# A gated cross-attention and top-2 expert kernel: the first expert blocks woven into the end of attention, with the block list made in two parts

## The chip, the cores and the metric

The kernel runs on one core of one Trainium2 chip. The metric is the device time of one execution in microseconds (us). Three runs of the kernel before gave 668.74, 669.03 and 669.3 us, median 669.03 us.

## What is computed

128 sequences of 64 tokens with 128 channels, 8192 tokens in all. The second half sends each token to 2 of 8 experts:

```python
x = x + tanh(g_xattn) * attention(layernorm(x), ctx, ctx)      # 16 heads of 8, rotary embedding, softmax over 64 keys
xt = layernorm(x)
top_v, top_i = top_k(xt @ gate_w.T + gate_b, 2)                # 8 experts, 2 per token
act = (xt @ w0[e].T + b0[e]) * silu(xt @ w1[e].T + b1[e])      # hidden size 256
x = x + tanh(g_ffn) * sum over the two e of softmax(top_v) * (act @ w2[e].T + b2[e])
```

On the inputs that the reference draws, the two choices of all tokens give the 8 experts 1401, 1266, 4381, 1471, 3562, 2468, 1370 and 465 rows, 16384 together. After the first 48 of the 64 tiles of 128 tokens it is 1055, 948, 3253, 1060, 2766, 1845, 1049 and 312.

## The kernel before, in words

Each engine has a program of its own, written out by hand, and they meet through semaphores.

**Attention.** `steps` runs one function `step(ii, k)` on each engine for steps s = -3 to 81. Step s handles a different tile in each stage of a pipeline: queries and keys in step t+1 to t+3 of tile t, scores in t+6 (PE L521, DVE L982 and L989), transposed probabilities in t+7, output projection in t+9, the second norm in t+11 (ACT L729 writes `routed`), gate logits in t+12, the two best experts in t+13, and each four tiles the places of their rows in `rows_by_expert` (PE L627 to L632, DVE L1027 to L1070). In step t+18 POOL sends the rows of tile t to their places with two indirect DMAs (L812). `routed` and `place_i` are rings of 8 tiles, so ACT L729 waits for the DMAs of tile t-8. A loop of `LAP` = 8 steps per iteration makes the steady part. The last 12 steps have less and less work: PE has nothing after step 77, POOL scatters up to step 81.

**The list.** After its last step DVE turns the counts of rows per expert into a list of 136 blocks of 128 rows (L1076 to L1117). A block belongs to one expert; its word holds the place of its rows, its expert, and one bit that says if its expert differs from that of the block 8 before it. Blocks go through 8 slots of `rows` and `wall` in SBUF, so a block whose expert is that of 8 blocks before finds its weights (`wall`, 900 values per partition) in place, and the DMA of them is not sent.

**SP.** The SyncE queue issues loads of x and context, moves rotated keys to their block-diagonal place (L406, 8 DMAs per two tiles), writes pad rows behind each expert's rows (L442), and then waits for the list and for every scatter (L445 to L449). After that `load_blocks` issues for each block one DMA of its rows (L457) and one of its weights (L460, conditional). From block 8 on it first waits until the slot is free: `weight_done` of 8 blocks before for the rows, `yb_done` of 8 blocks before for the weights.

**The blocks.** `block_steps` runs 136 blocks with 3 steps of drain. A block is transposed (PE L644, ACT L752), goes through both hidden products (PE L667), silu (ACT L760), the product of the two (DVE L1137), the output product (PE L653), its bias (DVE L1146) and its weight (ACT L766), and POOL L885 sends it to `results_by_slot`. DVE L1127 copies the block's home index as soon as its rows are transposed; from block 8 on it waits for the landing of the result of 8 blocks before. After the last block the results are read back, added in pairs to x and stored (L470 to L492).

Of the kernel before, what the change touches and what calls it, by code (L numbers as in the profile page):

```python
# [38 lines left out]
NOWHERE = 2 * TOKENS  # L39

# [5 lines left out]
LAP = 8  # L46
FIRST = 2
FILL = 2 * LAP + FIRST
# [3 lines left out]
BLOCK_DRAIN = 3  # L52
WALL = 2 * H + 2 * D + D + 4
# [22 lines left out]
def steps(engine, step):  # L76

    for k in range(NORM1, FILL):
        step(0, k)
    with engine.Fori(FILL // LAP, T // LAP - 1) as ii:  # L80
        for k in range(FIRST, LAP + FIRST):
            step(ii, k)
    for k in range(FIRST, LAP + SCATTER):
        step(T // LAP - 1, k)


def block_steps(engine, lap):

    lap(0, 8)
    with engine.Fori(1, BLOCKS // 8) as ii:  # L90
        lap(ii, 8)
# [3 lines left out]
def block(ii, k, lag):  # L95

    return 8 * ii + (k - lag)

# [6 lines left out]
def flamingo_block(nc, a, out):  # L105
    with ExitStack() as ctx:
# [7 lines left out]
        rows_dram = nc.dram_tensor("rows_by_expert", [E * REGION + P, ROW], F32, kind="Internal").ap()  # L114
        wall_dram = nc.dram_tensor("weights_by_expert", [E * P, WALL], F32, kind="Internal").ap()
# [62 lines left out]
        routed = sb("routed", [P, 8, 2, ROW])  # L178
# [14 lines left out]
        place_i = sb("place_i", [P, 8, 2], I32)  # L193
# [12 lines left out]
        blk_iota = sb("blk_iota", [P, BLOCKS])  # L206
        passed = sb("passed", [P, BLOCKS, E])
        passed_n = sb("passed_n", [P, BLOCKS, E])
        blk_e = sb("blk_e", [P, BLOCKS])
        blk_first = sb("blk_first", [P, BLOCKS])  # L210
        blk_live = sb("blk_live", [P, BLOCKS])
        blk_rel = sb("blk_rel", [P, BLOCKS])
        blk_row = sb("blk_row", [P, BLOCKS])
        blk_em = sb("blk_em", [P, BLOCKS])
        blk_row_i = sb("blk_row_i", [P, BLOCKS], I32)
        blk_new = sb("blk_new", [P, BLOCKS])
        blk_code = sb("blk_code", [P, BLOCKS])
# [94 lines left out]
        scat = [sem(f"scattered{i}") for i in range(8)]  # L312
# [3 lines left out]
        pad_ready = sem("pad_ready")  # L316
        r_in = [sem(f"rows_in{i}") for i in range(8)]
# [51 lines left out]
        def _(sp):  # L369
# [15 lines left out]
            def load_x(ii, k):  # L385
                t = tile(ii, k, 0)
                if not isinstance(ii, int) or ii > 0:
                    sp.wait_ge(bn1, t - LAP + 1)
                sp.dma_start(x[:, t, :], xd[bass.ts(t, P), :]).then_inc(x_in[k], 16)

            def load_ctx(ii, k):
                t = tile(ii, k, 0)
                if runs(ii, k, 4):
# [3 lines left out]
            def place_keys(ii, k):  # L397

                if k % 2 == 0 and runs(ii, k, 6):
                    n = LAP // 2 * ii + (k - 6) // 2  # L400
                    r = (k - 6) // 2 % 2
                    sp.wait_ge(k_rot_ready, n + 1)
                    if runs(ii, k, 10):
# [5 lines left out]
            for k in range(LAP):  # L409
# [3 lines left out]
            for k in range(LAP):  # L413
# [3 lines left out]
                place_keys(0, k)  # L417
            for part in range(3):
                load_expert(0, part)
            with sp.Fori(1, E - 1) as ii:  # L420
                for k in range(LAP):
# [4 lines left out]
            for k in range(LAP):  # L426
# [3 lines left out]
            for k in range(0, 6, 2):  # L430
                place_keys(E, k)
# [4 lines left out]
            sp.wait_ge(b_cols_done, 1)  # L436
            sp.dma_start(wall_dram.rearrange("(e p) c -> p e c", p=P)[:, :, 2 * H + 3 * D:WALL],
                         b01_cols[:].rearrange("p (e c) -> p e c", c=4)).then_inc(w_in2, 16)
# [772 lines left out]
```

## Time and profile before

| | us |
|---|---|
| median of 3 runs | 669.03 |
| the profiled execution's own time | 670.23 |
| its span, first to last instruction | 668.4 |
| PE busy | 546.5 (82%) |
| DVE busy | 492.6 (74%) |
| POOL busy | 449.9 (67%) |
| ACT busy | 441.7 (66%) |
| mean granted TensorE clock, as a share of full speed | 0.928 |

Busy time counts work only; register, branch, semaphore and DMA-issuing instructions are left out. The span cut in 40 slices shows two dense stretches of PE with a hole between them and a tail behind: attention, blocks, and the adding up of results.

### The profile page before, as it was taken

The page shows a single profiled execution, that of the slowest core. Times are in us where ns is not written, and L with a number is a line of the kernel's source. Part 1 is how long each engine was busy: PE and PEld are TensorE (multiplying, and loading weights), DVE is VectorE, ACT ScalarE, POOL GpSimd, SP SyncE. Part 2 cuts the span into 40 slices and gives each one's busy share as a digit, 9 for nine tenths or more (in the row PEclk, how much of TensorE's full clock was granted, in tenths as well). Part 3 has the DMA queues.
Part 4 walks back from the last instruction along what each step waited for, and adds up shares of the span by engine and source line. Part 5 has one row for each costly group of instructions (what it writes and reads, how often), then busy time and mean ns, then how long its engine had stood idle before and what let it go on. Part 6 is the DMA issues. An engine that isn't in the chain of part 4 may idle for free.

```text
span 668.4 us, 23340 instructions
## 1 busy us (share of the span) xinstructions
PE 546.5 (82%) x6379; PEld 448.3 (67%) x6379; DVE 492.6 (74%) x1863; ACT 441.7 (66%) x1215; POOL 449.9 (67%) x643
## 2 busy tenths in 40 slices
PE   1789999999999999999999301999999999999300
PEld 0456777677677777777766201988999999999300
DVE  6478999999999999999998360555666566656332
ACT  1477888888888888888888200666777677776200
POOL 5542457887888888788887764456666666657465
PEclk9899999999999999999999555899999999999755
DMA  3221212323213232121111023897348837589399
GB/s 100 66 66 51 70 51 64 90 64 84 71 61 86 64 86 66 57 75 55 47 41 41 32 64 99 273 318 255 91 116 292 292 93 223 175 289 306 134 326 316
DMA packets 81050, 86.11 MB, mean 129 GB/s; under 512 B 15932, under 2 KB 65503, under 8 KB 81008
## 3 DMA queue, kind: packets, MB, share of 16 engines
q1 hardware_dynamic: 72304, 68.59, 33.9%
q0 software_dynamic: 8448, 16.93, 7.2%
q8 instruction: 21, 0.34, 0.2%
q14 instruction: 21, 0.17, 0.1%
q10 hardware_dynamic: 256, 0.07, 0.1%
HBM read 92.80 MB, written 25.91 MB: 178 GB/s over the span
## 4 chain that ended last, share of the span: by engine, by line
PE 47%; issue 11%; POOL 10%; DMA 10%; DVE 10%; SPq 7%; ACT 3%; ACTq 1%; DVEq 1%; POOLq 0%
PE ps L667 14%; PE ps L653 7%; PE ps L535 5%; PE ps L595 5%; POOL rows_by_expert L812 4%; PE ps L521 4%; DMA k_bd<-results_by_slot 3%; PE ps L579 3%; DMA rows<-rows_by_expert 3%; DMA rows_by_expert<-routed,place_i 2%; SPq L406 2%; DVE peak L982 2%; PE ps L644 2%; PE ps L568 2%; POOL rstd L832 1%
## 5 line engine op out<-in xcount | busy, mean ns | idle before, releaser
L885 POOL DMA_INDIRECT results_by_slot<-yw,home_i x136 | 133.7, 983 | 84.2 <-DVE home_i L1127 66.9
L812 POOL DMA_INDIRECT rows_by_expert<-routed,place_i x128 | 126.9, 992 | 36.9 <-issue 33.2
L667 PE MATMUL ps<-rows_t,wall 128*128 128x128 f32 x1088 | 145.5, 277 | 0.0
L667 PEld LDWEIGHTS ps<-rows_t,wall 128*128 128x128 f32 x1088 | 134.3, 194 | 0.0
L1137 DVE SCALAR_TENSOR_TENSOR act_t<-ps,wall,silu 128x128 f32<-128x128 f32 x272 | 82.9, 346 | 69.6 <-ACT silu L760 65.2
L760 ACT ACTIVATE silu<-ps,wall 128x128 f32<-128x128 f32 x272 | 85.2, 364 | 55.0 <-PE ps L667 54.9
L535 PEld LDWEIGHTS ps<-ident,probs 128*128 128x128 f32 x512 | 54.6, 141 | 56.3 <-issue 37.5
L698 ACT COPY probs_t<-ps 128x512 f32<-128x512 f32 x128 | 68.9, 589 | 30.6 <-PE ps L535 30.5
L653 PE MATMUL ps<-wall,act_t 128*128 128x128 f32 x544 | 84.1, 277 | 1.4 <-DVE act_t L1137 1.4
L982 DVE TENSOR_REDUCE peak<-ps 128x16 f32<-128x1024 f32 x64 | 77.6, 1213 | 5.4 <-PE ps L521 5.2
L989 DVE TENSOR_TENSOR probs<-ps,peak 128x1024 f32<-128x1024 f32 x64 | 78.4, 1224 | 0.2
L521 PE MATMUL ps<-k_bd,q_rot 64*64 64x512 f32 x512 | 70.6, 621 | 9.2 <-DMA k_bd<-k_rot 4.5
L595 PE MATMUL ps<-turned,kq_by_dim 128*128 128x256 f32 x256 | 73.1, 409 | 2.1 <-ACT turned L702 1.4
L736 ACT ACTIVATE probs<-probs 128x512 f32<-128x512 f32 x128 | 72.9, 617 | 0.7 <-DVE probs L989 0.4
L653 PEld LDWEIGHTS ps<-wall,act_t 128*128 128x128 f32 x544 | 71.9, 192 | 2.1 <-DVE act_t L1137 1.8
L535 PE MATMUL ps<-ident,probs 128*128 128x128 f32 x512 | 70.3, 280 | 3.6 <-ACT probs L736 3.4
L644 PE MATMUL ps<-ident,rows 128*128 128x128 f32 x136 | 38.6, 284 | 30.5 <-DMA rows<-rows_by_expert 30.3
L752 ACT COPY rows_t<-ps 128x128 f32<-128x128 f32 x136 | 35.8, 263 | 31.9 <-PE ps L644 31.8
L766 ACT ACTIVATE yw<-y_sb,weight 128x128 f32<-128x128 f32 x136 | 54.3, 399 | 2.0 <-DVE y_sb L1146 2.0
L702 ACT COPY turned<-ps 128x512 f32<-128x512 f32 x75 | 45.1, 601 | 13.4 <-PE ps L549 9.7
L595 PEld LDWEIGHTS ps<-turned,kq_by_dim 128*128 128x128 f32 x256 | 44.0, 191 | 12.2 <-issue 1.4
L961 DVE TENSOR_TENSOR rope_mul<-ps,by_dim 128x512 f32<-128x512 f32 x64 | 44.1, 689 | 10.4 <-PE ps L595 8.3
(135 smaller groups left out, 1056.9 us busy)
## 6 DMA issues: line engine op xcount, KB each, us to landing
wall<-weights_by_expert SPq DMA_DIRECT2D x136, 450.0 KB
rows<-rows_by_expert SPq DMA_DIRECT2D x136, 65.0 KB
k_bd<-results_by_slot SPq DMA_DIRECT2D x16, 512.0 KB, 5.0
x_sb<-in_x SPq DMA_DIRECT2D x64, 64.0 KB, 2.3
ctx_in<-in_ctx SPq DMA_DIRECT2D x64, 64.0 KB
k_bd<-k_rot SPq DMA_DIRECT2D x256, 16.0 KB
out<-x_sb SPq DMA_DIRECT2D x16, 256.0 KB, 4.4
results_by_slot<-yw,home_i POOLq DMA_INDIRECT x136
```

What stands on the lines that cost most here:

```text
L521: last = nc.tensor.matmul(score_ps[64 * b:64 * b + 64, u, :], q_rot[rows_u, n, 2 * h + b, :], k_bd[rows_u, n, :, P * h + 64 * b:P * h + 64 ...
L535: last = nc.tensor.transpose(pt_ps[:, u, j * P:(j + 1) * P], probs[:, r, u, 2 * j:2 * j + 2, :].rearrange("p h k -> p (h k)"), ident[:])
L595: last = nc.tensor.matmul(proj_ps[:, 256 * turn:256 * turn + 256], w[:, turn, :], turned[:, r:r + 2, src, :], start=True, stop=True)
L653: last = nc.tensor.matmul(ps[:, 6 + r, 0:D], act_t[:, r, c, :], wall[:, q, 2 * H + c * D:2 * H + (c + 1) * D], start=(c == 0), stop=(c == 1))
L667: last = nc.tensor.matmul(ps[:, 2 * r + w, c * P:(c + 1) * P], wall[:, q, w * H + c * P:w * H + (c + 1) * P], rows_t[:, r, :], start=True, ...
L736: nc.scalar.activation(v, v, ACT.Exp, scale=SCALE).then_inc(exp_done, 1)
L760: nc.scalar.activation(silu[:, r, c, :], ps[:, 2 * r + 1, c * P:(c + 1) * P], ACT.Silu, bias=wall[:, (k - HIDDEN) % 8, WALL - 2 + c:WALL - ...
L812: nc.gpsimd.indirect_dma_start(out=rows_dram, out_offset=bass.IndirectOffsetOnAxis(ap=place_i[:, r, slot:slot + 1], axis=0), in_=routed[:, ...
L885: nc.gpsimd.indirect_dma_start(out=result_dram, out_offset=bass.IndirectOffsetOnAxis(ap=home_i[:, r, :], axis=0), in_=yw[:, r, :], in_offs ...
L982: nc.vector.tensor_reduce(peak[:, r], v, AX.X, ALU.max).then_inc(peak_done, 1)
L989: nc.vector.tensor_tensor(probs[:, r], v, peak[:, r].unsqueeze(3).to_broadcast([P, 2, 8, S]), ALU.subtract).then_inc(shifted, 1)
L1137: last = nc.vector.scalar_tensor_tensor(act_t[:, r, c, :], ps[:, 2 * r, c * P:(c + 1) * P], wall[:, (k - GLU) % 8, WALL - 4 + c:WALL - 3 + c],
```

## The change

The list is made in two parts. Once 48 tiles are placed (step 61), DVE lists blocks 0 to 87 from the full blocks of 128 rows that each expert has by then (`list_words`, part 0). After the last attention step it lists blocks 88 to 135 from the rest (part 1). In the new form one partition makes the word of one block, and SP sends the words to DRAM and back into one partition (`send_words`, `fetch_words`). SP sends the first words, fetches them, and loads the weights of blocks 0 to 7 between the last three placements of keys; the rows of blocks 0 to 7 follow as soon as the rows of 48 tiles have landed. Blocks 0 to 7 are issued in `steps`, two after each of the steps 78 to 81, on every engine; they use PSUM bank 4 for the transposed rows and bank 5 for the result. `routed` and `place_i` become rings of 16 tiles, and `LAP` is 16 (SP's own loops keep 8). Writing the pad rows moves between laps of `load_blocks`. Every block's transpose now waits for the copy of the block before it, not of two before.

```diff
+EARLY_TILES = 48
+EARLY = 88
-LAP = 8
+LAP = 16
+LOAD_LAP = 8
 FIRST = 2
-FILL = 2 * LAP + FIRST
+FILL = LAP + FIRST
+WOVEN = 1
@@ steps and block_steps
     for k in range(FIRST, LAP + SCATTER):
         step(T // LAP - 1, k)
+        if k >= LAP + SCATTER - 4:
+            for n in range(2 * (k - LAP - SCATTER + 4), 2 * (k - LAP - SCATTER + 5)):
+                block_step(n // 8, n % 8)
 def block_steps(engine, lap):
-    lap(0, 8)
-    with engine.Fori(1, BLOCKS // 8) as ii:
+    with engine.Fori(WOVEN, BLOCKS // 8) as ii:
         lap(ii, 8)
@@
+def rows_bank(ii, k):
+    return 4 if woven(ii) else 4 + k % 2
+def result_bank(ii, r):
+    return 5 if woven(ii) else 6 + r
@@ rings
-        routed = sb("routed", [P, 8, 2, ROW])
+        routed = sb("routed", [P, 16, 2, ROW])
-        place_i = sb("place_i", [P, 8, 2], I32)
+        place_i = sb("place_i", [P, 16, 2], I32)
-        scat = [sem(f"scattered{i}") for i in range(8)]
+        scat = [sem(f"scattered{i}") for i in range(16)]
@@ SP, behind the last loads of context
-            for k in range(0, 6, 2):
-                place_keys(E, k)
+            def send_words(part, first, count):
+                sp.wait_ge(list_ready, part + 1)
+                sp.dma_start(words_dram[first:first + count, :], blk_word[0:count, part:part + 1]).then_inc(words_in, 16)
+            def fetch_words(part, first, count):
+                sp.wait_ge(words_in, 32 * part + 16)
+                sp.dma_start(blk_words[:, first:first + count],
+                             words_dram[first:first + count, :].rearrange("b a -> a b")).then_inc(words_in, 16)
+            send_words(0, 0, EARLY)
+            place_keys(E, 0)
+            fetch_words(0, 0, EARLY)
+            place_keys(E, 2)
+            sp.wait_ge(words_in, 32)
+            sp.wait_ge(w_in2, 48 * E + 16)
+            first = listed(mybir.EngineType.SP, blk_words, 0, 8, 16 * E * REGION + 15,
...
+            for k in range(3):
+                sp.dma_start(wall[:, k, :], wall_dram[bass.ds(first[k] // 2 % 8 * P, P), :]).then_inc(wall_in[k], 16)
+            place_keys(E, 4)
+            for k in range(3, 8):
+                sp.dma_start(wall[:, k, :], wall_dram[bass.ds(first[k] // 2 % 8 * P, P), :]).then_inc(wall_in[k], 16)
@@
-            sp.wait_ge(pad_ready, 1)
-            for quad in (0, 4):
-                for at in listed(mybir.EngineType.SP, pad_i, quad, 4, (E - 1) * REGION + TOKENS):
-                    sp.dma_start(rows_dram[bass.ds(at, P), :], pad_rows[:]).then_inc(pads, 16)
-            sp.wait_ge(list_ready, 1)
-            sp.wait_ge(w_in2, 48 * E + 16)
-            for q in scat:
-                sp.wait_ge(q, 32 * T // 8)
-            sp.wait_ge(pads, 16 * (E + 1))
-            load_blocks(0, False)
-            with sp.Fori(1, BLOCKS // 8) as lap:
+            for q in range(16):
+                sp.wait_ge(scat[q], 32 * ((EARLY_TILES - 1 - q) // 16 + 1))
+            for k in range(8):
+                sp.dma_start(rows[:, k, :], rows_dram[bass.ds(first[k] // 16, P), :]).then_inc(r_in[k], 16)
+            for lap in range(1, WOVEN + 1):
+                load_blocks(lap, True)
+            sp.wait_ge(pad_ready, 1)
+            load_pads(0)
+            load_blocks(WOVEN + 1, True)
+            load_pads(4)
+            load_blocks(WOVEN + 2, True)
+            send_words(1, EARLY, BLOCKS - EARLY)
+            load_blocks(WOVEN + 3, True)
+            fetch_words(1, EARLY, BLOCKS - EARLY)
+            with sp.Fori(WOVEN + 4, EARLY // 8) as lap:
+                load_blocks(lap, True)
+            sp.wait_ge(words_in, 64)
+            for q in scat:
+                sp.wait_ge(q, 32 * T // 16)
+            sp.wait_ge(pads, 16 * (E + 1))
+            with sp.Fori(EARLY // 8, BLOCKS // 8) as lap:
                 load_blocks(lap, True)
@@ PE
-                    if block_runs(ii, k, ROWS_T + 2):
-                        pe.wait_ge(rt_ready, j - 1)
+                    if block_runs(ii, k, ROWS_T + 1):
+                        pe.wait_ge(rt_ready, j)
...
+                    if block_runs(ii, k, RESULT + 1) and woven(ii):
+                        pe.wait_ge(yb_done, j)
+                    elif block_runs(ii, k, RESULT + 2):
                         pe.wait_ge(yb_done, j - 1)
@@ ACT L729
-                    if runs(ii, k, XN2 + 8):
-                        act.wait_ge(scat[q], 32 * rounds(ii, k, XN2, 8))
+                    if runs(ii, k, XN2 + 16):
+                        act.wait_ge(scat[q], free)
@@ DVE, count_blocks (edges marks_full in part 0) and list_words
+                nc.vector.tensor_tensor(over[:], fill[:].unsqueeze(2).to_broadcast([P, E, T]),
+                                        edges[:].unsqueeze(1).to_broadcast([P, E, T]), ALU.is_gt).then_inc(lst, 1)
...
+                nc.vector.tensor_reduce(counts[:], over[:], AX.X, ALU.add).then_inc(lst, 1)
...
+                for back in range(2):
+                    nc.vector.tensor_scalar(passed[:, back, :], src[:], blk_at[:, back:back + 1], None,
+                                            ALU.is_le).then_inc(lst, 1)
...
+                nc.vector.tensor_tensor(blk_new[:], blk_em[:, 0:1], blk_em[:, 1:2], ALU.not_equal).then_inc(lst, 1)
...
+                nc.vector.tensor_tensor(blk_new[:], blk_new[:], lap_first[:], ALU.max).then_inc(lst, 1)
@@ DVE, at the end of the step that places tiles 44 to 47
+                    if isinstance(ii, int) and 4 * g + 4 == EARLY_TILES:
+                        dve.wait_ge(base_s, g + 1)
+                        list_words(count_blocks(0, marks_full, full), full, full, None, 0)
@@ DVE, behind the last step and the woven blocks
+            nc.vector.tensor_copy(pad_i[:], base[:]).then_inc(pad_ready, 1)
+            n = count_blocks(lst_early, marks, blocks_of)
+            nc.vector.tensor_scalar(taken[:], start_e[:], -1.0, float(EARLY), ALU.mult, ALU.add).then_inc(lst, 1)
...
+            list_words(n + 6, left, weight_e, taken[:, 0:1], 1)
```

## Rows read from the trace of the kernel before

**Rows 1.** The profile page, span in 40 slices: PE busy and granted clock.

```profile
PE   1789999999999999999999301999999999999300
PEclk9899999999999999999999555899999999999755
```

**Rows 2.** Busy time by stretches (PE, PEld, DVE, ACT, POOL), then PEclk, DMA share, GB/s.

```profile
200.00:300.00 100.00, 97.42 (x1361) 71.93 (x1358) 97.18 (x326) 83.79 (x193) 82.87 (x132) 1.00 0.26 73
```

**Rows 3.** Timeline, end of attention to first block: start, us, engine, line, operation [idle before].

```profile
399.79 1.04 POOL L812 DMA_INDIRECT rows_by_expert<-routed,place_i  x1 [0.82 <-POOL routed L866]
...
408.72 0.96 POOL L812 DMA_INDIRECT rows_by_expert<-routed,place_i  x1 [0.30 <-issue]
...
413.82 0.48 PE L644 MATMUL ps<-ident,rows 128*128 128x128 f32 x1 [25.20 <-DMA rows<-rows_by_expert]
```

**Rows 4.** Timeline of DVE, the list after attention.

```profile
389.63 0.15 DVE L1077 TENSOR_TENSOR fill<-base,bases 128x8 f32<-128x8 f32 x1
...
391.48 0.15 DVE L1091 COPY ends_b<-ends 128x1 f32<-128x1 f32 x1
...
392.35 1.29 DVE L1097 TENSOR_TENSOR passed<-blk_iota,ends_b 128x1088 f32<-128x1088 f32 x1
```

**Rows 5.** Timeline of POOL, one wait that the ring of 8 causes.

```profile
360.72 0.20 POOL L828 TENSOR_TENSOR neg_mean<-mv,minus_one 128x4 f32<-128x4 f32 x1 [0.92 <-DVE mv L1059]
```

**Rows 6.** DMA issues: count, KB each, us to landing; then SP's pad rows in time.

```profile
wall<-weights_by_expert SPq DMA_DIRECT2D x136, 450.0 KB
...
rows_by_expert<-routed,place_i POOLq DMA_INDIRECT x128, 2.4
391.52 5.44 SPq L442 DMA_DIRECT2D rows_by_expert<-pad_rows  x8
```

**Rows 7.** Timeline of DVE L1127, blocks 0, 5, 25, 31, 85, 86 and 135.

```profile
414.33 0.15 DVE L1127 CAST home_i<-rows 128x1 int32<-128x1 f32 x1 [14.83 <-PE ps L644]
...
425.58 0.14 DVE L1127 CAST home_i<-rows 128x1 int32<-128x1 f32 x1
...
456.69 0.14 DVE L1127 CAST home_i<-rows 128x1 int32<-128x1 f32 x1
...
467.36 0.15 DVE L1127 CAST home_i<-rows 128x1 int32<-128x1 f32 x1
...
545.55 0.14 DVE L1127 CAST home_i<-rows 128x1 int32<-128x1 f32 x1
...
547.00 0.14 DVE L1127 CAST home_i<-rows 128x1 int32<-128x1 f32 x1
...
620.84 0.14 DVE L1127 CAST home_i<-rows 128x1 int32<-128x1 f32 x1
```

**Rows 8.** SP's queue: lap of blocks 32 to 39, lap of 56 to 63, last block.

```profile
462.34 0.34 SPq L457 DMA_DIRECT2D rows<-rows_by_expert  x1
463.23 0.08 SPq L460 DMA_DIRECT2D wall<-weights_by_expert  x1
...
473.43 0.34 SPq L457 DMA_DIRECT2D rows<-rows_by_expert  x1
...
496.63 0.34 SPq L457 DMA_DIRECT2D rows<-rows_by_expert  x1
497.51 0.33 SPq L460 DMA_DIRECT2D wall<-weights_by_expert  x1
...
509.60 0.34 SPq L457 DMA_DIRECT2D rows<-rows_by_expert  x1
...
615.04 0.33 SPq L457 DMA_DIRECT2D rows<-rows_by_expert  x1
```

**Rows 9.** Stretches of 6 us among the blocks, columns as in the second group.

```profile
476.00:482.00 6.00, 6.00 (x57) 6.00 (x56) 3.89 (x22) 4.49 (x17) 3.93 (x4) 1.00 0.33 92
...
524.00:530.00 6.00, 5.19 (x47) 5.00 (x46) 3.57 (x19) 4.20 (x16) 3.93 (x4) 1.00 0.99 320
...
566.00:572.00 6.00, 6.00 (x55) 5.96 (x55) 4.03 (x21) 4.39 (x17) 3.93 (x4) 1.00 1.05 404
```

More of the change, by code:

```diff
@@ L73, in groups, with steps @@
     return (k - lag) % 4 == 0 and runs(ii, k, lag)
-def steps(engine, step):
+def steps(engine, step, block_step):
     for k in range(NORM1, FILL):
@@ L412, in _ @@
                     load_ctx(0, k)
-            for k in range(LAP):
+            for k in range(LOAD_LAP):
                 if k >= 4:
@@ L420, in _ @@
             with sp.Fori(1, E - 1) as ii:
-                for k in range(LAP):
+                for k in range(LOAD_LAP):
                     load_ctx(ii, k)
@@ L425, in _ @@
                     load_expert(ii, k)
-            for k in range(LAP):
+            for k in range(LOAD_LAP):
                 load_ctx(E - 1, k)
@@ new lines, in _ @@
+            send_words(0, 0, EARLY)
[5 more added lines that the diff above has]
+            first = listed(mybir.EngineType.SP, blk_words, 0, 8, 16 * E * REGION + 15,
+                           "the list is made from counts of rows on the chip, 128 to a block, clamped to the last expert")
+            for k in range(3):
+                sp.dma_start(wall[:, k, :], wall_dram[bass.ds(first[k] // 2 % 8 * P, P), :]).then_inc(wall_in[k], 16)
@@ L461, in load_blocks, with load_pads @@
                                  cond=code[k] % 2).then_inc(wall_in[k], 16)
-            load_blocks(0, False)
-            with sp.Fori(1, BLOCKS // 8) as lap:
+            for q in range(16):
+                sp.wait_ge(scat[q], 32 * ((EARLY_TILES - 1 - q) // 16 + 1))
+            for k in range(8):
+                sp.dma_start(rows[:, k, :], rows_dram[bass.ds(first[k] // 16, P), :]).then_inc(r_in[k], 16)
+            def load_pads(quad):
+                for at in listed(mybir.EngineType.SP, pad_i, quad, 4, (E - 1) * REGION + TOKENS,
+                                 "each is a region's start plus the number of rows in it, at most one per token"):
+                    sp.dma_start(rows_dram[bass.ds(at, P), :], pad_rows[:]).then_inc(pads, 16)
+            for lap in range(1, WOVEN + 1):
[15 more added lines that the diff above has]
+            with sp.Fori(EARLY // 8, BLOCKS // 8) as lap:
                 load_blocks(lap, True)
@@ L634, in step @@
                     last.then_inc(misc_done, 1)
-            steps(pe, step)
             def block_step(ii, k):
@@ L674, in lap @@
                     block_step(ii, k)
+            steps(pe, step, block_step)
             block_steps(pe, lap)
@@ L741, in step @@
                     nc.scalar.activation(odds[:], gap[:], ACT.Exp).then_inc(odds_s, 1)
-            steps(act, step)
             def block_step(ii, k):
@@ L771, in lap @@
                     block_step(ii, k)
+            steps(act, step, block_step)
             block_steps(act, lap)
@@ L873, in step @@
                     norms(ii, k)
-            steps(pool, step)
             def block_step(ii, k):
@@ L892, in lap @@
                     block_step(ii, k)
+            steps(pool, step, block_step)
             block_steps(pool, lap)
```

205 lines of the change are left out of this document (121 added, 84 removed).

## The prediction

> **What bounds the kernel now.** I read the 40 slices first. PE is at 9 tenths from slice 4 to 22, nearly idle for three slices, at 9 again for twelve, and then nothing; its granted clock falls to half (1.2 GHz) in the hole [rows 1]. So there are four parts: attention, a hole, blocks, a tail. The stretches say what each is bound by. In attention PE, DVE and POOL are all near full: in 100 us PE is busy 97.4, DVE 97.2, POOL 82.9 and POOL also sits about 0.3 us between two scatters [rows 2, 3]. The timeline of the hole shows PE's first block matmul at 413.82 after 25.2 us idle, so its last attention matmul ended at 388.6 [rows 3]. What fills it is POOL: the last 8 scatters start from 399.79 to 408.72, 1.28 us apart, and land 2.4 us after issue [rows 3, 6]. In the blocks PE is again the pace: from block 31 to 135 (467.36 to 620.84) 104 blocks take 153.5 us, 1.476 each, where an undisturbed one takes 1.45 (547.00 - 545.55 for one pair; most of the 135 gaps are so) [rows 7]. All figures below are in this profiled execution: 670.23 us, 1.2 above the median of 669.03. I work out by how much block 135's home copy moves from 620.84, since the tail behind it (drain, reading back, storing) is untouched, and take that off both.
>
> **Attention: the first list, +3.6.** DVE lists in step 61, in the dense part. Its price, from the list of before: fill, comparison and sum up to 391.48, less one copy of 0.2, is 1.65 us; three hops take 392.35 - 391.48 = 0.87; then come seven rounds of small instructions at 0.29 (the price of a hop), 2.0. Sum 4.5 us [rows 4]. The old wide instructions (1.29 each) shrink because a partition now makes one word. DVE has 2.8% slack there [rows 2], so nothing hides it: bounds 0 and 4.5, I take all. Queued behind it on DVE are the scores and rope products of step 62, for which PE and POOL wait. Ring of 16: ACT no longer waits for the scatter of 8 tiles before; what this gives back on POOL's path is the 0.92 us in which POOL waited for the statistics behind it [rows 5]. Net +3.6. The longer loop body changes no instruction count; I cost it at 0, bounds -1 and +1.
>
> **SP between the keys, 0.** One send and one fetch of words, 8 loads of weights (450 KiB each, 3.7 MB in all) and a load of values are put around the last three key placements, and move ahead of them. SP waits for the list before the third-last placement, which PE needs only three steps later; DVE, which makes PE's scores possible, has itself been held for as long. Cost if the cover fails: about the same 4.5 again.
>
> **Woven blocks, 14.5 earlier at block 11.** PE has nothing after 388.6 + 3.6 = 392.2, so block 0 starts there, 21.6 before 413.82. This lead isn't kept. POOL does all in order: pairs of tiles 60 and 61, result of block 0, pair of 62, results 1 and 2, pair of 63, results 3 and 4. Block j's home copy (from 8 on) waits for the landing of result j - 8. Result 1 is the 8th DMA: 408.7 + 2.4 + 3.6 = 414.7, block 9. Result 3 is the 12th: 399.79 + 11 x 1.28 = 413.8, landed with the delay at 419.8: block 11 [rows 3, 6]. Before, block 11 was at 425.58 + 6 x 1.45 = 434.3 [rows 7]. DVE's second list (4.5 and three more rounds, 5.7 us) stands behind woven block 7 and stalls PE too, from about 405 to 411, but ends before 414.7: hidden under POOL's scatters; without that cover it would cost up to 5.7. PE is idle or half idle from about 405 to 420, so its clock will be at half when the blocks resume. Before, blocks 0 to 5 took 11.25 us where 7.25 would do [rows 7]; that is 4.0, of which I charge 2.7, since pipes are full. By PE alone block 135 would then come at 419.8 + 2.7 + 124 x 1.45 = 602.3, **18.5 us earlier**.
>
> **What takes the place: weights are sent more often.** This is the step on which I stake the forecast. Weights are sent when the expert differs from 8 blocks before. Before, each expert's blocks lie together: 64 of the 136 were sent; the queue shows a sent one as 0.33 us and a skipped one as 0.08 [rows 8]. The counts of rows after 48 tiles give full blocks 8, 7, 25, 8, 21, 14, 8, 2; the first 88 of these need 52 sendings. What is left is 3, 3, 10, 4, 7, 6, 6, 4 blocks and 5 empty ones: 45 of those 48 differ from 8 before. Together 97, that is 33 more. Blocks 83 to 101 and 104 to 134 send all.
> SP's price: a lap of 8 that sends all takes 509.60 - 496.63 = 12.97, one that sends none 473.43 - 462.34 = 11.09 [rows 8]; 1.386 a block and 0.235 for a sending. (Check: blocks 32 to 135 before, 103 x 1.386 + 40 x 0.235 = 152.2; measured 615.04 - 462.34 = 152.7 [rows 8].) After, SP can free the slot of block 15 only when block 7 has its bias, about 416; then come half the pad rows, 5.44 / 2 and 0.6 of loads of values [rows 6], and the head of a lap, 0.9, so the rows of block 16 go out at about 420.6. From there 119 x 1.386 + 81 x 0.235 + 3.3 (second half of the pads) + 2 (words, more waits, my estimate, bounds 1 and 4) = 189.3, so rows of block 135 are issued at 609.9. A home copy came 5.8 us after its rows' issue at the end of before [rows 7, 8], 2 at least. So **615.7 by SP**.
> The DMAs' price: a block with weights moves 450 KiB of them [rows 6], 65 of rows (128 x 130 values) and 64 of results (128 x 128), 593 kB. With the DMA share at its top, stretches moved 320 to 404 GB/s [rows 9]: 1.85 to 1.47 us a block, against PE's 1.45. Without weights it is 0.33 x 1.45 = 0.48 [rows 9]. Rows of block 88 go out at 420.6 + 72 x 1.386 + 36 x 0.235 + 5.3 = 534.2, its home copy is at 537.2, and then 45 blocks at x and 3 x 0.48 follow: at 1.47 it ends at 604.8 (SP binds), at 1.78 at 618.7, at 1.85 at 621.9. 1.78 is what a stretch of before really took once its lead was gone: blocks 25 to 31, 10.67 us for 6 [rows 7]. Most of a long run is past its start, where I expect it faster. I take 617.3, between SP's 615.7 and 618.7: **3.5 us earlier**.
> The Trainium skill, page "DMA: Bandwidth & Descriptors", section Specifications, puts what HBM gives one core at about 358 GB/s. By that a block with weights would be an estimate of 1.66 us and SP would bind, at 615.7. The row of 404 GB/s [rows 9] is above it, so here the measurement decides and the page only lies inside the bounds.
>
> **Sum.** Attention +3.6, hole -18.5 with that and the clock in it, sendings and pads +15.0: -3.5. Profiled 666.7, median **665.5 us**.
>
> **Rivals.** (1) *Slower: DMA-bound blocks.* The long run of sendings goes at the rate of the slow stretch for all its length, and blocks 39 to 54, sixteen sendings in a row with SP only some 3 us ahead of PE, lose 3 more. It decides at x = (620.84 - 537.2 - 1.4) / 45 = 1.83 us, or at 1.76 with the loss before it. At 1.85 and 3 it gives 624.9: 673. For: 1.78 in the rows, 320 GB/s at a full share [rows 7, 9]. Against: 404 GB/s in another stretch. (2) *PE-bound.* If the lead of up to 8 slots hides the sendings, 18.5 come through: 650.5. Against: SP's own sum, for which the check holds. (3) *The gain is eaten exactly*: SP's 2 us turn to 4 and x is 1.78: within 0.2%, 669. (4) *It doesn't do what it says*: if the woven blocks wait for rows that SP loads late, they run beside nothing, and the sendings and the list remain: 675 or more. The scatters of the 48th tile are in POOL's step 65, thirteen steps before the woven blocks, so this is unlikely.
>
> **Chances.** 0.2% (1.3 us) is about what a measurement of this kernel can tell from no change. Forecast case, 659 to 667.7: 0.46. Rival 2, with gains beyond that: 0.08. Within 0.2%: 0.14. Rival 1: 0.29. Rival 4: 0.03. Faster 0.54, same 0.14, slower 0.32. The range of 8 in 10 leaves out rival 2 below and rival 4 and the worst of 1 above: 658.5 to 675. The forecast case alone: 659 to 667.7.
>
> **What would show it.** The step with L961 of step 62 comes 4 to 5 us late; PE's first block at about 390 to 393; a stall of PE of about 6 us behind block 7; block 11's home copy near 420; granted clock at half once more between 400 and 425; 97 sendings of 136 at 0.33 us, and q1's 68.6 MB up by about 15; DMA share near full from about 530 on with PE waiting for rows or weights, home copies 1.6 to 1.8 apart. It is wrong if PE is near full from 540 to 600 (rival 2), if the home copies there are over 1.83 apart (rival 1), or if the order of waits behind block 7 is another.

## The result, and the profile after

| | before | after |
|---|---|---|
| median, us (20 runs each) | 669.21 | 672.2 |
| lowest and highest run | 667.96, 672.95 | 669.18, 676.68 |
| the profiled execution | 670.23 | 674.85 |
| PE busy in it | 546.5 | 563.7 |
| bytes on q1 in it | 68.59 MB | 83.80 MB |

The ratio is 1.0043, 95% interval [1.003, 1.0056]: **slower by 0.4%**, where 665.5 and 0.5% faster were forecast. The profiled execution of the changed kernel is 2.65 us above its median, so for the main figures below I also give a second profile: that of the kernel of the experiments in which only POOL's laps 1 to 8 are written out (`e9_unroll_alone`), whose instructions up to the woven blocks are the same. It was profiled at 670.38 us and has a median of 670.91.

The slices of the page show where the hole went. [Rows 1] had three slices almost empty; now they are half full, and the blocks begin at slice 23.

```profile
PE   1789999999899999999789655799999999999300
PEclk9989999999899999999889768799999999999755
```

A second, smaller dip stands at slice 19, inside attention (19 x 16.8 = 320 us). The timeline of DVE and PE shows what it is. The first list starts at 328.02 and the next instruction behind it at 332.53, 4.5 us later. The peak of the next scores comes 9.94 us after the one before it, where it was 5.67 us in the kernel before, and PE waited 3.45 us for DVE. The first three lines are of the kernel before (scores of steps 61, 62 and 69, 38.3 us from the first to the last). The other lines are of the changed one, where steps 61 to 69 take 47.5 us.

```profile
322.41 1.22 DVE L982 TENSOR_REDUCE peak<-ps 128x16 f32<-128x1024 f32 x1
...
328.08 1.21 DVE L982 TENSOR_REDUCE peak<-ps 128x16 f32<-128x1024 f32 x1
...
360.72 1.23 DVE L982 TENSOR_REDUCE peak<-ps 128x16 f32<-128x1024 f32 x1
```

```profile
323.20 1.22 DVE L1118 TENSOR_REDUCE peak<-ps 128x16 f32<-128x1024 f32 x1
...
328.02 0.18 DVE L1032 TENSOR_TENSOR fill<-base,bases 128x8 f32<-128x8 f32 x1
...
332.45 0.16 DVE L1080 SCALAR_TENSOR_TENSOR blk_word<-blk_row,blk_code 128x1 int32<-128x1 f32 x1
332.53 0.69 DVE L1097 TENSOR_TENSOR rope_mul<-ps,by_dim 128x512 f32<-128x512 f32 x1
333.14 1.22 DVE L1118 TENSOR_REDUCE peak<-ps 128x16 f32<-128x1024 f32 x1
...
370.66 1.19 DVE L1118 TENSOR_REDUCE peak<-ps 128x16 f32<-128x1024 f32 x1
```

The timeline of SP's queue and of PE tells what came behind the list. SP sends the words at 332.64, and only then may it place the keys of the next two tiles; one of those issues took 3.51 us. PE's scores of two steps later wait 1.88 us for these keys.

```profile
332.64 0.37 SPq L469 DMA_DIRECT2D block_words<-blk_word  x1
333.47 0.52 SPq L439 DMA_DIRECT2D k_bd<-k_rot  x1
334.05 3.51 SPq L439 DMA_DIRECT2D k_bd<-k_rot  x1
...
341.40 0.45 SPq L474 DMA_DIRECT2D blk_words<-block_words  x1
```

```profile
333.28 2.07 PE L663 MATMUL ps<-turned,kq_by_dim 128*128 128x256 f32 x4 [3.45 <-DVE rope_mul L1097]
344.47 1.09 PE L589 MATMUL ps<-k_bd,q_rot 64*64 64x512 f32 x8 [1.88 <-DMA k_bd<-k_rot]
```

The stretches of 4 us (columns as in [rows 2]) add the third part: behind each of the two waits PE worked at a granted clock of 0.50 to 0.63, so at 1.2 GHz for part of the stretch, where all of it was at 2.4 GHz before.

```profile
330.00:334.00 4.00, 0.72 (x2) 0.64 (x3) 3.69 (x22) 1.69 (x5) 0.70 (x1) 0.74 0.02 2
334.00:338.00 4.00, 4.00 (x18) 2.27 (x16) 3.61 (x13) 1.15 (x2) 2.88 (x7) 0.50 0.17 39
...
342.00:346.00 4.00, 2.12 (x18) 1.25 (x17) 1.95 (x8) 2.05 (x5) 2.49 (x4) 0.94 0.16 43
346.00:350.00 4.00, 4.00 (x54) 3.41 (x53) 3.15 (x10) 2.14 (x5) 1.57 (x3) 0.63 0.33 100
```

The home copies of blocks 0, 7 to 11, 88 and 135 answer to [rows 7]. Blocks 8 to 11 wait for results that have to land, 11.2 us together. The rows of the chain that ended last give the landings as 3.65 and 4.8 us, where the scatters of before took 2.4 [rows 6].

```profile
396.90 0.15 DVE L1218 CAST home_i<-rows 128x1 int32<-128x1 f32 x1
...
413.09 0.15 DVE L1218 CAST home_i<-rows 128x1 int32<-128x1 f32 x1
418.59 0.15 DVE L1218 CAST home_i<-rows 128x1 int32<-128x1 f32 x1 [4.34 <-DMA results_by_slot<-yw,home_i]
420.92 0.15 DVE L1218 CAST home_i<-rows 128x1 int32<-128x1 f32 x1 [1.33 <-DMA results_by_slot<-yw,home_i]
423.57 0.15 DVE L1218 CAST home_i<-rows 128x1 int32<-128x1 f32 x1 [1.61 <-DMA results_by_slot<-yw,home_i]
428.56 0.15 DVE L1218 CAST home_i<-rows 128x1 int32<-128x1 f32 x1 [3.94 <-DMA results_by_slot<-yw,home_i]
...
548.06 0.14 DVE L1218 CAST home_i<-rows 128x1 int32<-128x1 f32 x1
...
625.48 0.15 DVE L1218 CAST home_i<-rows 128x1 int32<-128x1 f32 x1
```

```profile
419.83 3.65 DMA results_by_slot<-yw,home_i
423.66 4.80 DMA results_by_slot<-yw,home_i
```

In SP's queue the rows of blocks 16, 88 and 135 go out at:

```profile
426.21 0.35 SPq L500 DMA_DIRECT2D rows<-rows_by_expert  x1
...
542.61 0.33 SPq L500 DMA_DIRECT2D rows<-rows_by_expert  x1
...
618.17 0.33 SPq L500 DMA_DIRECT2D rows<-rows_by_expert  x1
```

And the stretch in which nearly every block sends its weights:

```profile
560.00:620.00 60.00, 57.12 (x478) 54.36 (x477) 35.54 (x183) 40.34 (x148) 36.12 (x37) 1.00 0.99 343
```

So the lead of 5.7 us that block 11 had (428.56 against 434.2) was gone by block 135: 625.48 against 620.84 in [rows 7].

### The profile page after: what moved, and what is told of

Same layout as the page of the kernel before. It is cut to its first block, busy times and chain, and to the rows that moved or that the text cites. A ratio compares the mean times of both kernels' runs of the same rounds, so it can differ in the third digit from the quotient of the medians.

```text
span 672.8 us, 22971 instructions
## 1 busy us (share of the span) xinstructions
PE 563.7 (84%) x6379; PEld 459.6 (68%) x6379; DVE 492.3 (73%) x1895; ACT 442.8 (66%) x1215; POOL 449.1 (67%) x644
## 3 DMA queue, kind: packets, MB, share of 16 engines
q1 hardware_dynamic: 77223, 83.80, 40.3%
## 4 chain that ended last, share of the span: by engine, by line
PE 51%; DMA 14%; issue 9%; DVE 9%; SPq 8%; POOL 5%; ACT 2%; ACTq 1%; DVEq 1%; POOLq 0%
PE ps L742 9%; PE ps L603 7%; PE ps L663 7%; PE ps L589 7%; DMA rows<-rows_by_expert 7%; PE ps L725 5%; PE ps L647 4%; SPq L439 3%; DMA k_bd<-results_by_slot 3%; DMA results_by_slot<-yw,home_i 3%; PE ps L636 3%; POOL rows_by_expert L891 2%; PE ps L714 2%; DVE peak L1118 2%; SPq L503 2%
## 5 line engine op out<-in xcount | busy, mean ns | idle before, releaser
L742 PE MATMUL ps<-rows_t,wall 128*128 128x128 f32 x1088 | 147.8, 280 | 0.0
L742 PEld LDWEIGHTS ps<-rows_t,wall 128*128 128x128 f32 x1088 | 136.4, 197 | 0.1
L725 PE MATMUL ps<-wall,act_t 128*128 128x128 f32 x544 | 87.6, 284 | 11.9 <-DVE act_t L1228 11.8
L603 PEld LDWEIGHTS ps<-ident,probs 128*128 128x128 f32 x512 | 56.7, 144 | 55.2 <-issue 30.6
L663 PE MATMUL ps<-turned,kq_by_dim 128*128 128x256 f32 x256 | 74.9, 417 | 5.7 <-DVE rope_mul L1097 3.5
L603 PE MATMUL ps<-ident,probs 128*128 128x128 f32 x512 | 72.7, 286 | 1.4 <-ACT probs L813 1.2
L784 ACT COPY v_bd<-ps 64x128 f32<-64x128 f32 x128 | 34.5, 269 | 21.3 <-PE ps L647 19.1
L714 PE MATMUL ps<-ident,rows 128*128 128x128 f32 x136 | 40.2, 295 | 6.4 <-DMA rows<-rows_by_expert 5.3
```

What stands on the lines that cost most here:

```text
L603: last = nc.tensor.transpose(pt_ps[:, u, j * P:(j + 1) * P], probs[:, r, u, 2 * j:2 * j + 2, :].rearrange("p h k -> p (h k)"), ident[:])
L663: last = nc.tensor.matmul(proj_ps[:, 256 * turn:256 * turn + 256], w[:, turn, :], turned[:, r:r + 2, src, :], start=True, stop=True)
L725: last = nc.tensor.matmul(ps[:, result_bank(ii, r), 0:D], act_t[:, r, c, :], wall[:, q, 2 * H + c * D:2 * H + (c + 1) * D], start=(c == 0) ...
L742: last = nc.tensor.matmul(ps[:, 2 * r + w, c * P:(c + 1) * P], wall[:, q, w * H + c * P:w * H + (c + 1) * P], rows_t[:, r, :], start=True, ...
```

## The experiments

Each experiment ran beside further runs of the kernel before, and its ratio is to those. Their median was 669.21 to 669.68 us from one group of runs to another, so a difference between two medians below can be off by half a microsecond.

My theory (A) after this profile: the loss has two parts. In attention the list costs 4.5 us and what stands behind it on SP as much again; in the blocks the 33 added sendings cost what the woven blocks gain. The rival (B) for the first part: the delay of the keys is hidden behind DVE's own, and what exceeds the list's price has another source, such as the loop of 16 steps. For the second part the question is whether the sendings are the price at all, and then whether it is their issuing or their bytes.

### Keys ahead of the words

```diff
-            send_words(0, 0, EARLY)
             place_keys(E, 0)
+            send_words(0, 0, EARLY)
```

> The third-last placement of keys (pair of tiles 58 and 59) goes out before SP waits for the first list, nothing else. Theory A (attention lost 10 us after the change: 4.5 for the list on DVE, some 5 because SP held these keys behind the list and its words, and PE's clock fell twice): the scores of tile 58 no longer wait for keys, attention ends 4 to 5 us earlier than in the changed kernel, time 667 to 668.5. Theory B (all of the 10 us follows from DVE's stall and the clock): within 1 us of the changed kernel, 671 to 673.

Measured: 670.51 us (11 runs), ratio 1.0018 [1.0007, 1.0029]; 1.7 us less than the changed kernel, and still slower than the kernel before. From the scores of step 61 to those of step 69 attention took 43.7 us; the changed kernel took 47.5 in its profile, but 45.3 in that of `e9_unroll_alone`, and before it was 38.3. The wait of PE for keys is gone; that of 3.5 us for DVE is not. So the keys behind the list cost 1.6 to 3.8 us from one execution to another. That is less than A had it and more than B.

```profile
322.94 1.22 DVE L1118 TENSOR_REDUCE peak<-ps 128x16 f32<-128x1024 f32 x1
...
366.63 1.19 DVE L1118 TENSOR_REDUCE peak<-ps 128x16 f32<-128x1024 f32 x1
```

### The loop of 16 and the longer rings alone

```diff
@@ before
-LAP = 8
+LAP = 16
-        routed = sb("routed", [P, 8, 2, ROW])
+        routed = sb("routed", [P, 16, 2, ROW])
-        place_i = sb("place_i", [P, 8, 2], I32)
+        place_i = sb("place_i", [P, 16, 2], I32)
```

> The kernel before with the rings of 16 and loops of 16 steps alone; no early list, nothing woven. Theory A: ACT's waits for scatters go, POOL's end of attention comes about 1 to 3 us earlier, time 666 to 668.5. Rival: the longer loop body costs a pause at its repetition (one step of 9.3 us was seen at step 34) and eats it: 669 to 671.

Measured: 668.93 us (12 runs), ratio 0.9993 [0.998, 1.0007]. Steps 61 to 69 took 37.8 us. The timeline shows one step of 8.93 us where the loop of 16 first repeats, in which PE and DVE wait for nothing that the profile shows (4.03 us on DVE in the changed kernel); but the time is unchanged. The longer loop and the rings show as no part of the loss, and as none of a gain.

```profile
173.13 1.22 DVE L984 TENSOR_REDUCE peak<-ps 128x16 f32<-128x1024 f32 x1
...
182.06 1.21 DVE L984 TENSOR_REDUCE peak<-ps 128x16 f32<-128x1024 f32 x1
```

### The first list twice

```diff
-                        list_words(count_blocks(0, marks_full, full), full, full, None, 0)
+                        list_words(count_blocks(0, marks_full, full), full, full, None, 0, lst)
+                        dve.wait_ge(lst, 24)
+                        list_words(count_blocks(24, marks_full, full), full, full, None, 0)
```

> The changed kernel with the first list computed twice over in step 61, same words, sent once. Theory A (DVE's list lies bare in the dense part): +4.5 for the list and up to 3 for keys that go out later and the clock, 676.5 to 680. If it has cover: 672 to 673.

Measured: 678.53 us (4 runs), ratio 1.0141 [1.0112, 1.017], 6.3 above the changed kernel. The step of the list grew from 9.94 to 14.44 us, by exactly the price of one list. From the scores of step 61 (325.53) to those of step 69 (375.37) it took 49.8 us, 2.4 more than in the profile of the changed kernel and 4.6 more than in the second profile. So the second list is bare in its own step; how much of it is left at the end of attention differs between the two profiles, and the median grew by more than a list.

```profile
339.97 1.22 DVE L1118 TENSOR_REDUCE peak<-ps 128x16 f32<-128x1024 f32 x1
...
375.37 1.19 DVE L1118 TENSOR_REDUCE peak<-ps 128x16 f32<-128x1024 f32 x1
```

### All 136 sent, in the kernel before

```diff
@@ before
-            nc.vector.tensor_tensor(blk_new[:, 8:], blk_em[:, 8:], blk_em[:, 0:BLOCKS - 8], ALU.not_equal).then_inc(lst, 1)
+            nc.vector.tensor_tensor(blk_new[:, 8:], blk_em[:, 8:], blk_em[:, 8:], ALU.is_equal).then_inc(lst, 1)
```

> The kernel before with the bit of every block set, so that weights are sent 136 times instead of 64; the result is the same. Theory A (a sending costs SP 0.235 us and the DMAs bring a block with weights in 1.65 us): the blocks take 135 x 1.65 = 223 us instead of 206.5, +16 us, about 685. If a block with weights takes 1.78 to 1.85: +34 to +43. If the eight slots hide the sendings: no change, 669.

Measured: 686.47 us (5 runs), ratio 1.0248 [1.0231, 1.0265], 16.9 more for 72 added sendings: 0.235 each, the price that [rows 8] gave SP. The home copies of blocks 0 and 135 are 225.2 us apart, 1.668 a block.

```profile
437.73 0.34 SPq L457 DMA_DIRECT2D rows<-rows_by_expert  x1
...
631.61 0.33 SPq L457 DMA_DIRECT2D rows<-rows_by_expert  x1
```

Rows 16 to 135 were issued in 193.9 us, 1.629 each; a lap of 8 that sends all took 12.97 before, 1.621.

### The second part's weights not sent

```diff
-                nc.vector.tensor_tensor(blk_new[:], blk_em[:, 0:1], blk_em[:, 1:2], ALU.not_equal).then_inc(lst, 1)
+                nc.vector.tensor_tensor(blk_new[:], blk_em[:, 0:1], blk_em[:, 1 - part:2 - part], ALU.not_equal).then_inc(lst, 1)
```

With part = 1 a block is compared with itself: blocks 96 to 135 use the weights that lie in their slots, 37 sendings less.

> The changed kernel, where in the second part of the list (blocks 88 to 135) only the first 8 blocks send their weights and the other 40 don't (37 sendings left out; these blocks compute with the weights that lie in the slots). Theory A (sendings eat the gain): blocks 88 to 135 go from 1.65 to 1.45 us each, 9 us less than the changed kernel, about 663. Theory C (the blocks are held by something else, the gap moved inside the blocks): under 2 us of change.

Measured: 665.28 us (5 runs), ratio 0.9928 [0.9915, 0.9941], 6.9 below the changed kernel, 0.19 per sending. Blocks 88 to 135 took 69.7 us instead of 77.4, and PE was at 50.00 of 50 us: PE is the pace once the sendings are gone.

```profile
545.14 0.15 DVE L1218 CAST home_i<-rows 128x1 int32<-128x1 f32 x1
...
614.81 0.14 DVE L1218 CAST home_i<-rows 128x1 int32<-128x1 f32 x1
```

```profile
560.00:610.00 50.00, 50.00 (x451) 50.00 (x451) 32.15 (x172) 37.13 (x140) 33.43 (x34) 1.00 0.31 88
```

### A quarter of the bytes, all sendings issued

That leaves two candidates for the pace of the second part: SP, which issues, and the DMAs, which are busy at 0.99.

```diff
             with sp.Fori(EARLY // 8, BLOCKS // 8) as lap:
-                load_blocks(lap, True)
+                load_blocks(lap, True, slice(0, 224))
```

> The changed kernel, in which each sending of blocks 88 to 135 carries 224 of the 900 weights per partition (so their products are of stale weights), so SP issues as many DMAs as before and a quarter of the bytes moves. Theory S (SP's issuing paces blocks 88 to 135: between the issues of rows 88 and 135 the changed kernel takes 75.6 us, the price of the laps of before is 75.7): rows 88 to 135 still take 74 to 76 us and the time stays within 1.5 us of the changed kernel's 672.2 (670.9 in the look at the same program with POOL's laps written out). Theory D (the DMAs' 0.99 busy share paces them, SP's issue only follows the slots): they take 69 to 71 us as with the sendings left out, and the time is 665 to 667.

Measured: 668.11 us (12 runs), ratio 0.9975 [0.9959, 0.9991], 4.1 below the changed kernel. The DMA share fell from 0.99 to 0.52, and rows 88 to 135 were still issued in 615.98 - 540.90 = 75.1 us; it was 618.17 - 542.61 = 75.6 with all bytes.

```profile
540.90 0.33 SPq L500 DMA_DIRECT2D rows<-rows_by_expert  x1
...
615.98 0.33 SPq L500 DMA_DIRECT2D rows<-rows_by_expert  x1
```

```profile
560.00:620.00 60.00, 58.94 (x495) 56.53 (x494) 36.46 (x190) 40.85 (x153) 37.40 (x39) 1.00 0.52 144
```

The pace of the issues is SP's own (S): in the 50 us from 560 to 610 SP waited 0.6 us for free slots in the changed kernel and 1.4 us here. Neither theory had the time, because the bytes have a price too. The last home copy came 3.6 us behind its rows' issue instead of 7.3, and the home copies of blocks 88 to 135 are 73.3 us apart, where they are 77.4 with all bytes and 69.7 with 37 sendings left out. Full DMAs don't slow the issues, but the blocks fall further behind them.

```profile
546.24 0.15 DVE L1218 CAST home_i<-rows 128x1 int32<-128x1 f32 x1
...
619.53 0.14 DVE L1218 CAST home_i<-rows 128x1 int32<-128x1 f32 x1
```

### The list at step 69

```diff
-EARLY_TILES = 48
-EARLY = 88
+EARLY_TILES = 56
+EARLY = 104
@@ SP
-            send_words(0, 0, EARLY)
             place_keys(E, 0)
-            fetch_words(0, 0, EARLY)
             place_keys(E, 2)
+            place_keys(E, 4)
+            send_words(0, 0, EARLY)
+            fetch_words(0, 0, EARLY)
...
```

This lists from 56 tiles, where the steps have become sparse, with SP's words behind all keys. It needs 87 sendings, not 97.

> The changed kernel with the first list made from 56 tiles in step 69 for blocks 0 to 103, behind the last keys; nothing is between keys. Theory A (of the loss in attention, the list on DVE in the dense part and the keys behind it are all of it): step 69 of DVE comes as in the kernel before, some 8 to 10 us earlier than in the changed kernel; behind it the list's 4.5 us lie in the thin part, and stay at 2 to 4. Sendings fall from 97 to 87, 2 us. Time 663 to 667. Theory C (the list costs wherever it stands): 667 to 670.

Measured: 664.64 us (6 runs), ratio 0.9928 [0.9903, 0.9953]: **faster than both kernels, 0.7% below the one before**. Steps 61 to 69 took 37.5 us and ended at 361.83 (before 360.72), block 11 at 420.30, block 135 at 616.23. Up to step 69 attention is as long as it was, and the woven blocks still run. But block 0 did not come earlier for it: SP sent the words at 371.16, waited 6.7 us for them to land, and issued the rows of block 0 only at 390.56, and PE waited 7.68 us for those rows. Block 0's home copy is at 396.01, where it was 396.90 and, in the second profile, 393.45. The gain comes behind it: blocks 0 to 11 took 24.3 us (31.7 and 28.8 in the changed kernel's two profiles), and blocks 11 to 135 195.9 (196.9 and 198.1). Moving the list also moved the keys and took ten sendings away; the share of each was not tried by itself.

```profile
324.37 1.22 DVE L1116 TENSOR_REDUCE peak<-ps 128x16 f32<-128x1024 f32 x1
...
361.83 1.19 DVE L1116 TENSOR_REDUCE peak<-ps 128x16 f32<-128x1024 f32 x1
```

```profile
395.50 0.48 PE L712 MATMUL ps<-ident,rows 128*128 128x128 f32 x1 [7.68 <-DMA rows<-rows_by_expert]
```

### Where POOL's last scatters stand

Here the eight scatters of tiles 60 to 63 leave their steps and go one into each of laps 1 to 8 of the blocks, which POOL's program then has written out.

```diff
-                if runs(ii, k, SCATTER):
+                if runs(ii, k, SCATTER) and not (isinstance(ii, int) and tile(ii, k, SCATTER) >= T - 4):
                     scatter(ii, k)
...
-            block_steps(pool, lap)
+            for ii in range(1, 9):
+                for k in range(8):
+                    block_step(ii, k)
+                    if k == 4:
+                        scatter(T // LAP - 1, LAP + SCATTER - 4 + (ii - 1) // 2, ((ii - 1) % 2,))
...
```

> The changed kernel; POOL's 8 scatters of tiles 60 to 63 no longer stand between the first results but one in each of laps 1 to 8. Theory A (the blocks behind the seventh wait for results of 8 blocks before, which stand behind those scatters): the 11 us that DVE waits for landed results are gone, the second list's 5.5 us on DVE are what is left, blocks 8 to 11 come 7 to 9 us earlier, time 664 to 667. Theory D (SP's queue with pad rows and weights holds these blocks anyway): under 2 us.

Measured: 673.46 us (6 runs), ratio 1.0069 [1.0045, 1.0094]: not faster. Yet in the profile (670.2, the fastest of its six runs) block 11 came at 416.80 and block 135 at 613.58, 11.8 and 11.9 us ahead of the changed kernel's and 5.4 and 6.8 ahead of the second profile's. 6.2 us of that went at the end: POOL's last addition ended at 659.1 and the span at 668.1, 9.0 later, where it is 2.75 in the changed kernel; in the last 6 of these microseconds no engine and no DMA is busy. To see what lengthens the end, the next kernel writes the laps out and leaves the scatters where they are.

```diff
-            block_steps(pool, lap)
+            for ii in range(1, 9):
+                lap(ii, 8)
...
```

> The changed kernel, in which POOL's laps 1 to 8 of the blocks are written out (as in the two kernels that spread the last scatters) while the scatters stay where they are. In those two kernels the last addition on POOL ended 9.0 and 9.0 us before the end of the span, and 2.75 us before it in the changed kernel; their tail behind block 135 was 54 us instead of 47.5. Theory (the longer written-out program of POOL is what lengthens the end): here the span ends about 9 us behind POOL's last addition, and the time is 6 us above that of the changed kernel, near 678. Rival (the order of the scatters does it, or it is nothing that lasts): the span ends 2.7 to 3 us behind the last addition and the time is that of the changed kernel, 670 to 674.

Measured: 670.91 us (10 runs), ratio 1.0034 [1.0012, 1.0056]. The span ended 2.8 us behind the last addition. So the theory of POOL's longer program fell. What the run gave is the second profile of the changed kernel: scores of steps 61 and 69 at 321.97 and 367.24, block 11 at 422.23, blocks 88 and 135 at 543.34 and 620.36.

```profile
321.97 1.22 DVE L1122 TENSOR_REDUCE peak<-ps 128x16 f32<-128x1024 f32 x1
...
367.24 1.19 DVE L1122 TENSOR_REDUCE peak<-ps 128x16 f32<-128x1024 f32 x1
...
422.23 0.15 DVE L1222 CAST home_i<-rows 128x1 int32<-128x1 f32 x1 [0.23 <-DMA results_by_slot<-yw,home_i]
...
620.36 0.14 DVE L1222 CAST home_i<-rows 128x1 int32<-128x1 f32 x1
```

### All of it together

The kernel with the list at step 69, the scatters one to a lap as above, and the second list on DVE not in one piece but one round behind each block of laps 1 to 4. SP writes the pad rows and sends the second words later too. Only the end of DVE's part is shown.

```diff
@@ DVE
-            list_words(n + 6, left, weight_e, taken[:, 0:1], 1)
+            rounds_left = second_list()
+            for ii in range(1, 5):
+                for k in range(8):
+                    block_step(ii, k)
+                    next(rounds_left, None)
...
```

> The first list in step 69 for blocks 0 to 103 (as in the run with the list at step 69), POOL's last scatters spread over laps 1 to 8, the second list spread over the steps of laps 1 to 4 on DVE, one round per step, and the pad rows and words later in SP's queue. Theory A: attention ends as before, no stall of DVE for the second list, no wait for landed results; what is left against a PE-bound run are 87 sendings. 650 to 658. If the sendings bind more (1.78 us a block in the whole run): 660 to 665.

Measured: 664.36 us (6 runs), ratio 0.9931 [0.9904, 0.9957], the same as with the list at step 69 alone. Block 135 came at 608.41, 7.8 earlier than there, and again 9.0 us passed between POOL's last addition and the end of the span.

The last one has the eight scatters one behind every second block of laps 1 and 2:

```diff
-            for ii in range(1, 9):
+            for ii in range(1, 3):
                 for k in range(8):
                     block_step(ii, k)
-                    if k == 4:
-                        scatter(T // LAP - 1, LAP + SCATTER - 4 + (ii - 1) // 2, ((ii - 1) % 2,))
+                    if k % 2 == 1:
+                        n = 4 * (ii - 1) + k // 2
+                        scatter(T // LAP - 1, LAP + SCATTER - 4 + n // 2, (n % 2,))
```

> The kernel with the list at step 69, the last eight scatters spread and the second list spread over four laps (before: 664.36 us), in which the eight scatters go one behind every second block of laps 1 and 2, so that POOL has two laps written out and not eight. Theory (length of POOL's program sets the long end): the span ends under 4 us behind POOL's last addition and the time is 657 to 660. Rival (the long end comes with the order of the scatters or with the written-out laps of DVE): 9 us as before, and 663 to 666.

Measured: 663.36 us (4 runs), ratio 0.9892 [0.9859, 0.9926], the lowest median of all, though its interval overlaps those of the two kernels at 664.64 and 664.36. The span ended 2.7 us behind the last addition, as the theory had it, but block 135 came at 612.34, 3.9 us later than with the scatters over eight laps, so the time is in the rival's range though its 9 us did not come. DVE's laps are written out here too, and the end is short, so they alone do not lengthen it. As in the two others with the list at step 69 (7.68 and 8.72 us), the first block waits for its rows:

```profile
395.88 0.47 PE L715 MATMUL ps<-ident,rows 128*128 128x128 f32 x1 [8.88 <-DMA rows<-rows_by_expert]
```

**Left open:** the 9 us at the end came in the two kernels that have the scatters over eight laps, and in neither of the two others; each was profiled once, so whether the order brings it or the execution is not settled.

## Why the prediction was wrong

The forecast put the home copy of block 135 3.5 us ahead of 620.84, at 617.3. It came at 625.48 in the profile and at 620.36 in the second profile. Point by point:

- **The list, 4.5 us: right.** 4.51 in the trace, and doubled it cost 4.5 more in its step. The 0.92 us that the ring was to give back did not show: with the rings alone the time did not change.
- **"SP between the keys, 0": this is the step that failed**, with it the +3.6 of attention. The end of attention moved by +9.9 (6.5 in the second profile); its steps 61 to 69 grew by 9.2 and 7.0: the list's 4.5, the keys' 1.6 to 3.8, and 0.9 of another source. I argued that PE needs the keys only three steps later and that DVE is held for as long. But SP had the keys of two tiles to place when it was let go, 8 issues of up to 3.5 us, and then the words and the next eight; PE stood for them 1.88 us (0.47 in the second profile). The runs price that at 1.6 to 3.8 us; the prediction's own "about the same 4.5 again" if the cover fails was the right warning and too high. That 0.9 us, 43.7 - 38.3 - 4.5, stays with the keys ahead; in that kernel too PE works at half clock behind its stall, which I had expected only between 400 and 425. That the clock is what the 0.9 us are was not tried by itself. With the keys ahead the kernel was still 0.2% slower than the kernel before, so this step alone did not turn the sign.
- **Block 11, 14.5 earlier: 5.7 in the profile, 12.0 in the second.** The order of waits was as told: a stall behind block 7 under the second list, then blocks 8 to 11 released by landings. Measured from attention's end (scores of step 69) block 11 should have come after 55.5 us; it came after 57.9 and 55.0. So the working comes out within 2.4 us and carries attention's error; the landing that I took at 2.4 us was 3.65 and 4.8 us in the first of these profiles.
- **97 sendings: right.** 15.2 MB more on q1 are 33 of 460.8 kB.
- **What a sending costs: right in SP's sum.** Rows 16 to 135 were predicted at 189.3 us and took 192.0 and 188.8; from row 88 on 75.7 was predicted, 75.6 came. In the DMAs' price I took 1.78 us a block for the long run; 1.65 came (77.4 us for 47). The quarter-size sendings show SP as the pace of the issues there, and that the full bytes cost another 4.1 us (77.4 against 73.3) behind them, where my sum expected either SP or the DMAs to set the pace. 343 GB/s is under the 404 of a short stretch [rows 9], and I had let that row speak against the page. The Trainium skill, page "DMA: Bandwidth & Descriptors", section Specifications, puts HBM's limit for one core at about 358 GB/s, by which I had estimated 1.66 us a block and SP as the bound; the measured 1.65 and the 343 GB/s of 60 us agree with it, the short stretch of 404 does not. But 1.65 doesn't show that limit at work, since SP's own price for a block with a sending, 12.97 / 8 = 1.62 [rows 8], is as near.
- **The gap between issue and home copy.** 5.8 us before, 7.3 and 6.6 after. Rows 16 and 135 went out at 426.21 and 618.17, 5.6 and 8.3 later than worked out; for the first, the terms that I gave add up to 420.2 from 416, not 420.6. SP's end had 5.8 us behind the last rows in it and I added 1.6, which the 7.3 bear out.
- **The rivals.** Rival 1 (slower) named DMA-bound blocks at over 1.83 us; they took 1.65, so the sign came out on its side by another cause. Rival 2 (all 18.5 come through) fell with the sendings. The tail is untouched, as said: 47.3 against 47.6 us.

In sum, of the 8.2 us between 617.3 and 625.48, attention is 6.3 and blocks 8 to 11 are 2.4; blocks 12 to 88 add 2.1 and those behind them give back 2.7. In the second profile, 3.1 late, attention is 2.9, and what the blocks add and give back is even. The forecast rested on a net gain of 3.5 us. The error in attention, 2.9 to 6.3 us, is as large as that, and the keys that I had put at nothing are 1.6 to 3.8 of it.

## What to carry to other kernels

A serial piece of small instructions cost its full length here where its engine was near full, and also what queued up behind the queue that waited for it: look for its place after the dense part. With the list eight tiles later the dense part was as long as before and the weave gained 0.7%, though the first woven block then waited 7.68 us for its rows. When a queue is made to wait, price what it has to issue on being let go, not only the wait. And where work is cut in two, count what the cut undoes: here 33 more loads of weights, with a price in the time to issue them and a price in their bytes. Price both, as neither hid the other in full.

## What the runs showed of the hardware

- One issue of a small DMA on SP took 3.51 us in the profile of the changed kernel and 2.80 in the second profile, the second and the third issue behind the sending of 88 words to DRAM; the other seven of those eight took 0.4 to 0.6. All six kernels that have these keys behind the words show one such issue (2.80 to 3.51 us); in the kernel with the keys ahead none of these issues took over 1.9 us. I had taken SP's issues as constant.
- PE idle for 3.45 us in dense work was followed by a granted clock of 0.50 in the next 4 us (1.2 GHz).
- Where the loop of 16 steps first repeats, one step takes 9 us for 5.7, with PE and DVE waiting for nothing that the profile shows, and without cost in the end. About twice as many instruction packets are fetched in the whole run (41 on q8, 21 before); that the fetching is the pause was not shown.
- A quarter of the bytes per DMA left the pace of issue as it was (75.1 against 75.6 us for 47 blocks), and took 3.7 us off the way from the last issue to its home copy (7.3 to 3.6).
- The same attention, in five kernels, took 45.3, 45.3, 45.6, 47.4 and 47.5 us over its steps 61 to 69. The two longer ones are those in which the slow issue took 3.51 us (2.80 to 2.90 in the others) and in which the granted clock fell a second time: from 346 to 350 it was 0.65 and 0.63 there and 1.00 in the three others.
